# First loads in another order with the adapters' parts side by side, and the last rows' biases, functions and tiles in another order

## The diff under test

At the start, x is issued first on SP's queue and all four parts of W on ACT's; the late half of x, the angles and the adapters come ahead of the first projection weights. Ten products of zeros into an unused bank stand ahead of the first real products, which begin on high parts as soon as these are there. The high and low parts of four adapters (64 columns each) stand side by side in one 128-column stationary tile, so that one pass over x gives both; ACT copies each half of the partitions over to the other, DVE adds them, and the second product likewise takes the high part of u in partitions 0 to 63 and the low part in 64 to 127, against a doubled B. The second half's adapter product and one more base product move ahead of the first projections.

At the end, the first six `up` products, and the splits of w1, move by a step; the functions and the polynomial's thirds of rows 4 and on are spread over steps 63 to 66 and listed in another order behind them; `turn`, `down` and the transposes of the late rows are interleaved in another order on PE, ACT and DVE; and b2, loaded once, is added by POOL behind all weight splits, for a row only after both of its experts (row 7: before).

```diff
-UP_STEPS = ((53, 54, 55, 55), (56, 57, 58, 59), (52, 54, 59, 60))
...
+UP_STEPS = ((52, 53, 54, 55), (57, 58, 58, 59), (52, 54, 59, 59))
...
+B2_ROWS = (0, 1, 2, 3, 7, 4, 5, 6)
...
-UPS_AT = {61 + u: (u,) for u in range(6)}
+UPS_AT = {60 + u: (u,) for u in range(6)}
...
+        la_hl = sb("la_hl", 2 * B * KT * R, F32R, at=at_a_f)
+        lb_hi = [sb("lb_hi_0", C, F32R, at=at_probs_1), sb("lb_hi_1", C, F32R, at=at_pT + 4 * B * P)]
+        lb_lo = [sb("lb_lo_0", C, F32R, at=at_hT_lo + 4 * (3 * B * P + C)), sb("lb_lo_1", C, F32R, at=at_pT + 4 * (B * P + C))]
...
-            sp.dma_start(slots[0:1, :], itok.unsqueeze(0)).then_inc(s_slots, 16)
             for k in range(KT):
-                if k % 2 == 0:
-                    sp.dma_start(W_sb[:, k * C:(k + 1) * C], W_T[:, k]).then_inc(s_WT[k], 16)
                 sp.dma_start(x_early[:, k * C:(k + 1) * C], x_T[:, k, 0:C]).then_inc(s_x_early[k], 16)
+                if k == 0:
+                    sp.dma_start(slots[0:1, :], itok.unsqueeze(0)).then_inc(s_slots, 16)
+            sp.dma_start(x_late[:].rearrange("p (k n) -> p k n", k=KT), x_T[:, :, C:2 * C]).then_inc(s_x_late, 16)
+            for i, src in enumerate((c_cos[:, 0:P], c_sin[:, 0:P], c_cos[:, C:C + P], c_sin[:, C:C + P])):
+                sp.dma_start(angles[:, i * P:(i + 1) * P], src).then_inc(s_angles, 16)
...
+            load_adapters(sp, (4, 5, 6, 7))
+            for to, src in (
+                    (bias_rows[0:KT, :], bias.rearrange("(k p) -> k p", p=P)),
+                    (lora_pick[0:H64, 0:HB], c_lora[0:H64, 0:HB]), (lora_pick[H64:P, 0:HB], c_lora[0:H64, 0:HB]),
+                    (bias_rows[KT:KT + NE * KT, :], b1.rearrange("e (k p) -> (e k) p", p=P))):
+                sp.dma_start(to, src).then_inc(s_small, 16)
+            sp.wait_ge(s_lora[1], 16 * B)
+            sp.dma_start(lb_rows(1, 1), lb_rows(1, 0)).then_inc(s_lb[1], 16)
             for i in range(RAW):
                 load(i)
-            load_adapters(sp, (4, 5, 6, 7))
...
-            for k in (1, 3):
+            for k in range(KT):
...
-            for i in early[:2]:
-                split_hi(i)
-            for half in range(2):
-                act.wait_ge(s_lora[half], 16 * B)
-            act.copy(la_hi[:].rearrange("p (c b r) -> p c b r", c=KT, b=B), la_raw_v)
-            act.copy(lb_hi[:], lb_raw[:]).then_inc(s_lora_hl, 1)
-            for i in early[2:4]:
-                split_hi(i)
             act.wait_ge(s_x_late, 16)
             for i in range(8, 12):
                 part(i)
-            for i in early[4:6]:
+            for half in range(2):
+                act.wait_ge(s_lora[half], 16 * B)
+            for half in range(2):
+                ins = act.copy(la_hl_v[:, half, 0], la_raw_v[:, half])
+            ins.then_inc(s_la_hi, 1)
+            for half in range(2):
+                act.wait_ge(s_lb[half], 16)
+                act.copy(lb_hi[half][:], lb_raw[half][:]).then_inc(s_lb_hi, 1)
+            def swap_u(half):
+                act.wait_ge(s_u, half + 1)
+                act.wait_ge(s_la_lo, 1) if half == 0 else act.wait_ge(s_uT, 1)
+                act.copy(u_swap[0:H64], bank(6 + half)[H64:P])
+                act.copy(u_swap[H64:P], bank(6 + half)[0:H64]).then_inc(s_u_swap, 1)
+            swap_u(0)
+            for i in early[:2]:
                 split_hi(i)
+            swap_u(1)
             act.wait_ge(s_bias, 2)
             for j in range(4):
                 cond_out(j)
+            for i in early[2:6]:
+                split_hi(i)
...
+                if n == 65:
+                    apply(4)
+                    apply(5)
...
+                if n == 63:
+                    apply(0)
+                    apply(1)
                 if n == 64:
                     terms(4)
-                    for i in range(0, 6):
-                        apply(i)
+                    apply(2)
+                    apply(3)
...
+            a_hi(0)
+            a_hi(1)
             for i in range(APART, len(CHUNKS)):
                 split_hi(i)
+            h2T_evacuate(4)
             terms(7)
-            a_hi(0)
-            a_hi(1)
-            h2T_evacuate(4)
             h2T_evacuate(5)
-            h2T_evacuate(6)
+            a_hi(2)
             for i in range(12, 16):
                 apply(i)
-            a_hi(2)
+            a_hi(3)
+            h2T_evacuate(6)
             apply(16)
             apply(17)
-            a_hi(3)
+            a_hi(4)
             h2T_evacuate(7)
-            a_hi(4)
-            for i in range(18, 24):
+            apply(18)
+            apply(19)
+            a_hi(5)
+            for i in range(20, 24):
                 apply(i)
-            a_hi(5)
             a_hi(6)
...
+            for i in range(8, 12):
+                part(i)
+            dve.wait_ge(s_la_hi, 1)
+            for half in range(2):
+                ins = dve.tensor_tensor(la_hl_v[:, half, 1], la_raw_v[:, half], la_hl_v[:, half, 0].bitcast(F32), ALU.subtract)
+            ins.then_inc(s_la_lo, 1)
...
             def own_adapter(half):
-                dve.wait_ge(s_u, half + 1)
+                dve.wait_ge(s_u_swap, half + 1)
                 at = slice(half * C, (half + 1) * C)
-                link(dve.tensor_tensor(u_f[:, at].rearrange("p (b t) -> p b t", b=4),
-                                       bank(6 + half).rearrange("p (b t) -> p b t", b=4),
-                                       lora_pick[:, 4 * half:4 * half + 4].unsqueeze(2).to_broadcast([P, 4, P]),
-                                       ALU.mult))
-                link(dve.tensor_copy(u_hi[:, at], u_f[:, at]))
-                dve.tensor_tensor(u_lo[:, at], u_f[:, at], u_hi[:, at].bitcast(F32), ALU.subtract).then_inc(s_uT, 1)
-            own_adapter(0)
+                link(dve.tensor_tensor(u_f[:, at], bank(6 + half), u_swap[:], ALU.add))
+                link(dve.tensor_tensor(u_f[:, at].rearrange("p (b t) -> p b t", b=HB),
+                                       u_f[:, at].rearrange("p (b t) -> p b t", b=HB),
+                                       lora_pick[:, 0:HB].unsqueeze(2).to_broadcast([P, HB, P]), ALU.mult))
+                link(dve.tensor_copy(u_hl[:, at], u_f[:, at]))
+                dve.tensor_tensor(u_hl[H64:P, at], u_f[H64:P, at], u_hl[H64:P, at].bitcast(F32),
+                                  ALU.subtract).then_inc(s_uT, 1)
             dve.wait_ge(s_tables, 1)
             dve.tensor_copy(tables[:], bank(5)).then_inc(s_tables, 1)
+            own_adapter(0)
...
-                dve.wait_ge(s_b2_sum, r + 1)
+                if u % (TOP * HB) == 0:
+                    dve.wait_ge(s_share, u // (TOP * HB) + 1)
+                if r == B - 1:
+                    dve.wait_ge(s_b2_sum, B2_ROWS.index(r) + 1)
...
-                if n in (65, 66):
-                    for i in range(3):
-                        poly_third(n - 61, i)
+                if n == 64:
+                    poly_third(4, 0)
+                if n == 65:
+                    poly_third(4, 2)
+                if n == 66:
+                    poly_third(5, 0)
+                    poly_third(5, 1)
             add_item(63)
+            poly_third(5, 2)
+            a_lo(0)
+            a_lo(1)
             poly_third(6, 0)
-            add_b1(5)
+            h2T_evacuate(4)
             poly_third(6, 1)
             add_b1(6)
             poly_third(6, 2)
-            a_lo(0)
-            a_lo(1)
-            h2T_evacuate(4)
-            add_b1(7)
             h2T_evacuate(5)
             poly_third(7, 0)
+            a_lo(2)
             poly_third(7, 1)
+            add_b1(7)
+            add_expert(0)
             h2T_evacuate(6)
-            add_expert(0)
-            a_lo(2)
             poly_third(7, 2)
+            a_lo(3)
             add_expert(1)
-            a_lo(3)
+            a_lo(4)
+            add_expert(2)
             h2T_evacuate(7)
-            add_expert(2)
-            a_lo(4)
+            a_lo(5)
+            add_expert(3)
             gate_evacuate(1)
-            add_expert(3)
-            a_lo(5)
+            a_lo(6)
             route_logits(1)
             route_experts(1)
             add_expert(4)
-            a_lo(6)
+            a_lo(7)
             add_expert(5)
-            a_lo(7)
             route_shares(1)
             add_expert(6)
             add_expert(7)
...
+            pool.wait_ge(s_lora[0], 16 * B)
+            pool.dma_start(lb_rows(0, 1), lb_rows(0, 0)).then_inc(s_lb[0], 16)
...
             def add_b2(r):
-                half = r // HB
-                if r == 0:
-                    pool.wait_ge(s_b2_first, 16 * NE)
-                    pool.wait_ge(s_poly, HB)
-                if r == HB:
+                done = B2_ROWS.index(r)
+                if done == 0:
                     pool.wait_ge(s_b2, 16)
-                    pool.wait_ge(s_poly, B)
-                pool.wait_ge(s_share, half + 1)
+                pool.wait_ge(s_share, r // HB + 1)
```

(138 more changed lines are left out.)

12 lines of the change are left out of this document (2 added, 10 removed).

## The program it belongs to

```python
# x (8, 128, 512); per row one of 32 adapters of rank 16
c = x @ W.T + b + 2 * ((x @ A[adapter]) @ Bm[adapter])      # conditioning
q, k, v = c @ Wq, c @ Wk, c @ Wv                             # 32 query heads, 8 groups, head size 128
o = softmax(causal(rope(q) @ rope(k).T / sqrt(128))) @ v
x = x + o @ Wo + bo
h = polyval(coeffs, x)                                       # degree 7
score = softmax([h, mean|text| / mean|vision|] @ gate_w + gate_b)
two = top2(score of the row's first token)                   # two of three experts per row
f = (tanh, gelu, silu)
x = x + sum(share_e * (f_e(h @ w1[e] + b1[e]) @ w2[e] + b2[e]) for e in two)
```

## Where the time went without the edit

| what | value |
| --- | --- |
| time, median of 3 runs | 743.76 us (743.15 to 745.18) |
| profiled execution, its own time | 743.39 us |
| its span in the profile | 741.4 us |
| PE busy, share of the span | 712.9 us, 96% |
| DVE busy | 418.9 us, 57% |
| ACT busy | 456.0 us, 62% |
| POOL busy | 513.0 us, 69% |
| mean granted TensorE clock | 0.988 of full speed |

### One profiled run, no edit

How to read it: one execution, slowest core, us unless ns; L and a number is a source line. 1 busy time by engine, 2 the same in 40 slices (tenths; PEclk the granted TensorE clock), 3 DMA queues, 4 the chain that set the end, 5 groups by cost and what they waited for, 6 DMA issues and landing times.

```text
span 741.4 us, 12203 instructions
## 1 busy us (share of the span) xinstructions
PE 712.9 (96%) x3669; PEld 600.8 (81%) x3669; DVE 418.9 (57%) x969; ACT 456.0 (62%) x1244; POOL 513.0 (69%) x489
## 2 busy tenths in 40 slices
PE   5999999999999999999999999999999898879998
PEld 4788888888888888888888888888878776657886
DVE  2643555555555555465555567677467654986333
ACT  4445665656766775666566767777576557546453
POOL 4568789768777987785469648876997778920630
PEclk9999999999999999999999999999999999789999
DMA  7624012102221322221001101121342331210001
GB/s 205 189 70 170 10 29 58 58 15 57 72 73 47 94 73 80 64 75 40 30 28 57 44 29 58 43 71 58 100 108 93 97 93 46 79 43 30 30 15 42
DMA packets 52944, 49.59 MB, mean 67 GB/s; under 512 B 4418, under 2 KB 39122, under 8 KB 52882
## 3 DMA queue, kind: packets, MB, share of 16 engines
q1 hardware_dynamic: 52162, 47.97, 22.0%
q10 hardware_dynamic: 432, 0.59, 0.3%
q0 software_dynamic: 288, 0.27, 0.1%
HBM read 46.72 MB, written 2.10 MB: 66 GB/s over the span
## 4 chain that ended last, share of the span: by engine, by line
PE 86%; DVE 5%; issue 2%; SPq 2%; ACT 2%; POOL 1%; DMA 1%; DVEq 0%; ACTq 0%
PE psum L1249 21%; PE psum L1250 21%; PE psum L1251 21%; PE psum L1375 7%; PE psum L1444 3%; PE psum L1445 3%; PE psum L1446 3%; PE psum L1361 2%; PE psum L1358 1%; PE psum L1472 1%; DMA angles<-c_sin 1%; POOL W_lo L1142 0%; SPq L472 0%; DVE late_prep L875 0%; DMA raw<-in_L_ffn_w 0%
## 5 line engine op out<-in xcount | busy, mean ns | idle before, releaser
L1142 POOL TENSOR_TENSOR W_lo<-raw,W_hi 128x512 fp32r<-128x512 f32 x132 | 171.8, 1323 | 15.0 <-ACT W_hi L570 15.0
L709 ACT ACTIVATE probs<-probs,neg_max 128x64 f32<-128x64 f32 (+1 forms) x256 | 93.0, 364 | 135.9 <-DVE neg_max L1032 135.9
L1223 POOL TENSOR_TENSOR probs<-probs,row_inv 128x128 f32<-128x128 f32 (+1 forms) x128 | 62.1, 506 | 122.7 <-DVE row_inv L861 122.5
L1249 PE MATMUL psum<-hT_hi,W_hi 128*128 128x512 f32 x320 | 129.9, 406 | 0.0
L1251 PE MATMUL psum<-hT_hi,W_lo 128*128 128x512 f32 x320 | 125.3, 392 | 0.0
L1250 PE MATMUL psum<-hT_lo,W_hi 128*128 128x512 f32 x320 | 125.2, 391 | 0.0
L1249 PE MATMUL psum<-W_hi,oT_hi 128*128 128x512 f32 x256 | 103.0, 402 | 11.0 <-DVE oT_lo L1006 8.7
L1172 POOL TENSOR_TENSOR rot_s<-rot_s,tables 128x512 f32<-128x512 f32 x80 | 103.2, 1290 | 6.1 <-ACT rot_s L599 5.6
L1250 PE MATMUL psum<-W_lo,oT_hi 128*128 128x512 f32 x256 | 101.6, 397 | 0.0
L1251 PE MATMUL psum<-W_hi,oT_lo 128*128 128x512 f32 x256 | 101.2, 395 | 0.0
L999 DVE TENSOR_TENSOR acc<-psum,acc 128x512 f32<-128x512 f32 x64 | 43.9, 686 | 81.8 <-PE psum L1251 81.8
(11 more groups left out here) (209 smaller groups left out, 1513.1 us busy)
## 6 DMA issues: line engine op xcount, KB each, us to landing
raw<-in_L_attn_Wq SPq DMA_DIRECT2D x48, 256.0 KB, 2.8
raw<-in_L_attn_Wo SPq DMA_DIRECT2D x48, 256.0 KB, 2.8
raw<-in_L_ffn_w SPq DMA_DIRECT2D x20, 256.0 KB, 2.8
raw<-in_L_attn_Wk SPq DMA_DIRECT2D x12, 256.0 KB, 2.8
raw<-in_L_attn_Wv SPq DMA_DIRECT2D x12, 256.0 KB, 2.9
acc<-in_x SPq DMA_DIRECT2D x4, 512.0 KB, 5.3
out<-acc SPq DMA_DIRECT2D x8, 256.0 KB, 2.0
b_bc<-in_L_ffn_b SPq DMA_DIRECT2D x2, 768.0 KB, 4.3
```

The costliest lines, as they stand in the source:

```text
L709: ins = act.activation(part, part, ACT.Exp, bias=neg_max[:, col:col + 1], accum_out=row_sum[:, col:col + 1])
L1142: pool.tensor_tensor(packed_view(lo, kind), split_view(raw_of(i), kind), packed_view(hi.bitcast(F32), kind), ALU.subtract).then_inc(s_lo, 1)
L1223: ins = pool.tensor_tensor(part, part, inv[:, :, th:th + 1].to_broadcast([P, 2, (th + 1) * H64]), ALU.mult)
L1249: pe.matmul(to, s_h, m_h, start=first and i == 0, stop=False)
```

## Timing with the edit

Slower: a run takes 0.65% more time than it did.

The changed kernel takes 748.92 us (median of 7 runs, 747.05 to 749.67) against 743.76 us before: the ratio is 1.0065, with a 95% interval of 1.0052 to 1.0078. The profiled execution took 749.03 us, its span is 747.4 us, 6.0 us more than before. TensorE is busy 2.8 us longer, with six matmul records fewer, and its mean granted clock is 0.981 instead of 0.988.

The account below looks back on a forecast made before the run. The prediction took TensorE to bound the kernel, with matmuls 96% of the span. From 743.8 us it took 6 us at the start and 9 us at the end, giving 728.8 us, between 721 and 738.

Parts of the forecast that it names:

- The start saves 6 us on TensorE: Start: earlier first products 1.5 us, idle products about 2 us, sixteen products dropped 3.6 us, less 1 us: 6 us saved.
- I subtract 1 us: Start: cost of Wq loads coming behind the adapters' loads and of copying u across partitions, put at 1 us.
- Of 11 us of idle time and 7 us of slow products at the end, half comes back: 9 us: End: 11 us idle and 7 us of half-rate products could come back; VectorE's work remains, so half, 9 us.
- taking the b2 sums off GpSimd shortens the wait: End: moving b2 sums behind the weight splits, with polynomial thirds spread, shortens TensorE's waits; part of the 9 us.
- The sum: Whole kernel: 743.8 us less 6 us at the start and 9 us at the end gives 728.8 us.
- The strongest way to the other side: Late Wq loads starve first projections; b2 sums hold up VectorE and last stores: near 747 us; slower given 0.03.

## Looking back

### Why the prediction was wrong

The prediction gave 728.8 us, 15 us less than before; the measured time is 748.92 us, 5.2 us more.

- *The start saves 6 us on TensorE.* As to TensorE, nearly right: it had done the work ahead of the first scores at about 57.1 us instead of 63.13 us, by an earlier first product, ten idle products that bring the clock up (the first real products start 0.26 us apart, 0.43 us before), and sixteen products fewer. The step that failed is the term behind it, "I subtract 1 us" for the later loads of Wq and the copies of u. It cost about 6.9 us: TensorE waited 4.26 us for GpSimd and ran on at the lower clock, and by the first transposes of probabilities the gain of 6 us had become a loss of 0.8 us. GpSimd must split twelve weight chunks and rotate six tiles before the first scores. Before, it finished 0.15 us ahead of them, and had itself waited 3.45 us for TensorE's projections on the way; the change moved its first split from 12.13 to 23.12 us and left it idle for 4.88 us more, and from then on GpSimd and not TensorE set the first scores. With the start's half alone the kernel took 744.15 us, no faster than before. With ScalarE rounding four chunks earlier for GpSimd, and nothing else, the changed kernel fell from 748.92 to 743.13 us, and TensorE was 4.0 us ahead of the kernel before at the first transposes: most of the saving was there to be had.
- *Of 11 us of idle time and 7 us of slow products at the end, half comes back: 9 us.* Between item 56 of the attention and the second down product 8.7 us came back: the waits ahead of the last three items, 6.22 us together, shrank to 1.35 us, and the clock held up to the first down product. With the start's half alone the two longest of them stood as before. So the end's half does shorten them, as forecast; which of its moves does, the b2 sums or the polynomial's thirds, is not shown. That the size fits is partly luck: the forecast took half of everything, but these waits mostly went and the third, of 4.95 us, came back as 5.67 us ahead of the first down product, which starts 0.2 us after GpSimd's last weight split. There the step failed by which taking the b2 sums off GpSimd shortens the wait: GpSimd, free of them, stood idle for 4.35 us until ScalarE, with other work listed first, had rounded the chunks. This is read from the times and the program and was not tried.
- *The sum had only what the change removes.* No term stood for what the reordering puts in new places; the sum had these costs at nothing. The first chunk of w1, moved from step 53 to 52, is a fifth chunk in a step, and the buffer of raw weights holds four: its load waits for GpSimd, ScalarE stalls 3.69 us and TensorE 4.57 us, and 6.3 us were lost between items 48 and 56. With that one number put back 4.8 us of these were gone and the changed kernel took 742.58 us. Later, the logits' products moved behind one more down product, so that the fifth expert sum, listed behind the routing on VectorE, came after TensorE needed it: 3.06 us idle and a lower clock, and, with smaller waits, 6.3 us lost between the second down product and the ninth up product. With that sum listed ahead of the routing 3.4 us of these were gone and the kernel took 745.02 us.
- *The strongest way to the other side*, at 747 us, was that late Wq loads starve the first projections while the b2 sums hold up VectorE and the last stores. Its time is near the measured one, its mechanism only in part: the first Q projection came 2.6 us earlier than before, and it was GpSimd that the late loads held up. The b2 sums do stretch operations on VectorE (the routing took 5.0 us instead of 3.4 us), and hold the store of row 6, with 1.2 us at the end; what they cost TensorE was not tried by itself.

The main cause of the measured outcome is thus not one cost: the 8.7 us won at the end are outweighed by two new waits in program order, with 6.3 us lost around each, and the start's 6 us were waited off at the first scores, for GpSimd. In the two profiles 0.8 + 6.3 - 8.7 + 6.3 + 1.2 us make 5.9 of the 6.0 us by which the span grew. With these three edits together the changed kernel takes 734.77 us, 1.1% less than the kernel before (ratio 0.9892, interval 0.9875 to 0.9910).

### What to carry to other kernels

Before counting a saving on the busiest engine, look where another engine hands it its next input, how long before that input was ready, and what that engine itself had waited for. Here GpSimd finished 0.15 us ahead of TensorE, no idle time of TensorE showed it, and the change let it start 11 us later: the wait was then on TensorE's path, and the saving went into it. When a program order is changed, check each moved line against the buffers of its new step (here a fifth load in a ring of four) and against what now stands ahead of it in the same engine's list; a profile of before can only show the waits that go, not those that come. Small waits in several places were separate here: the gains of the three edits added up almost fully, 1.73% of 1.86%.

### What the runs showed of the hardware

Two of the routing's operations on VectorE, of 4 and 12 elements a partition, which take 0.16 and 0.17 us in the kernel before, took 0.83 and 1.14 us while GpSimd ran a 128x512 operation. They ended 0.02 and 0.03 us after that operation (at 683.66 and 685.03 us), so they look blocked by it and not slowed down. Others beside it kept their time (the reciprocal at 682.64 us, 0.18 us), and one with a single input was stretched too (1.14 us at 691.16 us). Of the large ones, some with both inputs in SBUF stretched (0.68 to 1.78 us for the product of two tiles), while the additions of PSUM and SBUF looked at here stayed at 0.68 to 0.75 us. The Trainium skill, GPSIMD Engine Reference, in its table of specifications, says that GpSimd's SBUF interfaces are shared with VectorE, and that it contends with VectorE's instructions that have two SBUF inputs; the trace agrees.

Idle times of one length had different prices in clock. At the same down product an idle time of about 3.05 us was followed by the lower clock in the changed kernel (0.63 us per 512-column product from 688.41 us on) and by the full one in the kernel with one chunk of w1 put back (0.39 to 0.40 us from 683.27 us on). Ahead of item 56, 2.20 us were followed by the full clock in the kernel before (0.39 to 0.40 us per product) and 2.30 us by the lower one with the start's half alone (0.63 us from 586.31 us on). So a wait's price in clock can't be read from its length alone.
